# A residual input copied to the output early, and the result added to it by accumulating transfers

## What was changed

In the first stage SyncE, after each load of a group of edges, copies one pair of tiles (512 KB) of `x` to the output, device memory to device memory, on the queue of the other loads. In the last stage nothing loads `x`: VectorE copies the transposed pair from PSUM into `Z`, over the pair that was transposed, and GpSimd issues a transfer that adds it to the output in device memory. GpSimd waits once for all copies before the first of these.

```diff
+            def copy_x(k):
+                if isinstance(k, int) and k >= PAIRS:
+                    rows = slice(PAIRS * 2 * CH, N)
+                    src_ap, dst_ap = (a[rows, :].rearrange("(p g) c -> p (g c)", p=TP // 7) for a in (x, out))
+                else:
+                    src_ap, dst_ap = pair_of(x, k), pair_of(out, k)
+                sp.dma_start(dst_ap, src_ap).then_inc(x_copied, 16)
...
                 if i % 2 == 0:
                     load_edges(2 * k + i // 2 + 1, (i // 2 + 1) % 2, True)
+                    copy_x(2 * k + i // 2)
...
-            def reload_x(k, i, free=True):
-                if free:
-                    sp.wait_ge(zT_ready, k - 1)
-                n, w = added_shape(k)
-                src_ap = pair_of(x, k) if w == 2 * COLS else nodes_of(x, FULL - 1 + k - PAIRS, 0, tail=(k > PAIRS))
-                sp.dma_start(x_place(k)[0:n, 0:w], src_ap).then_inc(x_again[i], 16)
-
-            def store(k):
-                sp.wait_ge(out_ready, k + 1)
-                n, w = added_shape(k)
-                dst_ap = pair_of(out, k) if w == 2 * COLS else nodes_of(out, FULL - 1 + k - PAIRS, 0, tail=(k > PAIRS))
-                sp.dma_start(dst_ap, x_place(k)[0:n, 0:w]).then_inc(out_stored, 16)
...
+            pool.wait_ge(x_copied, 16 * (PAIRS + 1))
+            for k in range(PAIRS + 2):
+                pool.wait_ge(out_ready, k + 1)
+                if k < PAIRS:
+                    dst_ap = pair_of(out, k)
+                else:
+                    dst_ap = nodes_of(out, FULL - 1 + k - PAIRS, 0, tail=(k > PAIRS))
+                pool.dma_start(dst_ap, out_place(k), accum_op=ALU.add).then_inc(out_stored, 16)
+            pool.wait_ge(out_stored, 16 * (PAIRS + 2))
...
-            def finish(k, bank, i, use):
+            def finish(k, bank):
                 n, w = added_shape(k)
-                dve.wait_ge(x_again[i], 16 * (use + 1))
                 dve.wait_ge(zT_ready, k + 1)
-                o = x_place(k)[0:n, 0:w]
                 turned = ps[:, 2 * bank:2 * bank + 2, :].rearrange("p b n -> p (b n)")[0:n, 0:w]
-                nc.vector.tensor_tensor(o, turned, o, ALU.add).then_inc(out_ready, 1)
+                nc.vector.tensor_copy(out_place(k), turned).then_inc(out_ready, 1)
```

More of the change, by code:

```diff
@@ L179, in added_shape, with out_place @@
             return P, 2 * COLS
[L181 to L185, removed]
+        def out_place(k):
+            n, w = added_shape(k)
+            if isinstance(k, int) and k > PAIRS:
+                return work[0:n, 0, 0:w]
+            return Z[0:n, bass.ds(k * 2 * COLS, w)]
         def averaged(i, n=1):
@@ L203, in build_kernel @@
         W3_in = sem("W3_in")
-        x_again = [sem(f"x_again{i}") for i in range(6)]
+        x_copied = sem("x_copied")
         out_stored = sem("out_stored")
@@ L345, in _ @@
                     load_x(AHEAD + 2, 2, True)
+                    copy_x(0)
                 else:
@@ L358, in _ @@
             load_edges(2 * XEND, 0, True)
+            copy_x(2 * XEND - 1)
             park(FULL - 5, 0)
@@ L369, in _ @@
             load_edges(EFULL, 0, True, last=True)
+            copy_x(EFULL - 1)
+            copy_x(PAIRS)
             def load_sums(c, r, free):
@@ L863, in _ @@
                     chain(nc.vector.tensor_tensor(v(SHIFT3), v(T3), v(MS3), ALU.subtract))
-            def finish(k, bank, i, use):
+            def finish(k, bank):
                 n, w = added_shape(k)
-                dve.wait_ge(x_again[i], 16 * (use + 1))
                 dve.wait_ge(zT_ready, k + 1)
-                o = x_place(k)[0:n, 0:w]
                 turned = ps[:, 2 * bank:2 * bank + 2, :].rearrange("p b n -> p (b n)")[0:n, 0:w]
-                nc.vector.tensor_tensor(o, turned, o, ALU.add).then_inc(out_ready, 1)
+                nc.vector.tensor_copy(out_place(k), turned).then_inc(out_ready, 1)
             for k in range(12):
-                finish(k, k % 4, k % 6, k // 6)
+                finish(k, k % 4)
             with dve.Fori(1, PAIRS // 12) as k:
                 for i in range(12):
-                    finish(12 * k + i, i % 4, i % 6, 2 * k + i // 6)
+                    finish(12 * k + i, i % 4)
             for k in range(PAIRS, PAIRS + 2):
-                finish(k, k % 4, k % 6, k // 6)
+                finish(k, k % 4)
         @block.scalar
```

## The computation

```python
def _batchnorm(h, gamma, beta):
    mean = jnp.mean(h, axis=0)
    var = jnp.var(h, axis=0)
    return (h - mean) * jax.lax.rsqrt(var + BN_EPS) * gamma + beta

# edge_index[0] is src, 50000 edges
sums = jax.ops.segment_sum(edge_attr, src, num_segments=N_NODES)
counts = jax.ops.segment_sum(jnp.ones((edge_attr.shape[0],)), src, num_segments=N_NODES)
v_e = sums / jnp.maximum(counts, 1.0)[:, None]
comb = jnp.concatenate([h, v_e, global_attr[batch]], axis=1)   # h = relu(layernorm(x))
out = _batchnorm(jax.nn.relu(comb @ W1 + b1), g1, bt1)
out = _batchnorm(jax.nn.relu(out @ W2 + b2), g2, bt2)
out = _batchnorm(jax.nn.relu(out @ W3 + b3), g3, bt3)
return x + out
```

## The kernel as it stood

| | |
|---|---|
| time, median of 3 (lowest to highest) | 1392.81 us (1389.56 to 1393.04) |
| the profiled execution's own time, and its span | 1387.72 us, 1385.9 us |
| busy, share of the span | PE 73%, DVE 66%, ACT 54%, POOL 53% |
| HBM read, written | 149.28 MB, 98.61 MB |
| chain that ended last | POOL 35%, issue 29%, DMA 19%, PE 9% |

### Profiler output for the unedited kernel

How to read it: one execution, slowest core, us unless ns; L and a number is a source line. 1 busy time by engine, 2 the same in 40 slices (tenths; PEclk the granted TensorE clock), 3 DMA queues, 4 the chain that set the end, 5 groups by cost and what they waited for, 6 DMA issues and landing times.

```text
span 1385.9 us, 23370 instructions
## 1 busy us (share of the span) xinstructions
PE 1008.1 (73%) x4998; PEld 693.6 (50%) x4998; DVE 914.5 (66%) x3262; ACT 746.5 (54%) x1720; POOL 739.9 (53%) x542
## 2 busy tenths in 40 slices
PE   1257568987877798887887984388888788685674
PEld 1135446766656676665665662255555431114553
DVE  4446458777777777777775642276777579895444
ACT  6755447776767767767763221022333268587800
POOL 5004368888888888888888888555555400000000
PEclk9999657566766655656666556699999889796665
DMA  9999845566566566677665443599887610005999
GB/s 373 414 413 396 297 82 102 94 122 103 94 117 105 98 113 131 128 139 153 133 128 86 64 61 18 140 300 293 281 248 243 210 39 1 0 1 216 420 419 394
DMA packets 153756, 248.35 MB, mean 179 GB/s; under 512 B 74300, under 2 KB 75260, under 8 KB 153724
## 3 DMA queue, kind: packets, MB, share of 16 engines
q1 hardware_dynamic: 86012, 182.02, 39.4%
q0 software_dynamic: 57344, 13.22, 16.5%
q10 hardware_dynamic: 10368, 52.72, 9.4%
HBM read 149.28 MB, written 98.61 MB: 179 GB/s over the span
## 4 chain that ended last, share of the span: by engine, by line
POOL 35%; issue 29%; DMA 19%; PE 9%; DVE 5%; ACT 2%; POOLq 1%; ACTq 1%; SPq 0%; DVEq 0%
POOL edge_sums L502 29%; DMA edge_sums<-Z 11%; DMA Z<-in_x_dram 7%; PE ps L1196 7%; POOL work L546 6%; DVE ps L786 1%; DVE Z L570 1%; DVE Z L872 1%; PE ps L1148 1%; DVE vec L821 1%; ACTq L948 1%; ACT Z L1037 1%; ACT Z L910 1%; PE ps L1222 0%; PE ps L1141 0%
## 5 line engine op out<-in xcount | busy, mean ns | idle before, releaser
L502 POOL DMA_INDIRECT edge_sums<-Z x392 | 611.0, 1559 | 251.7 <-issue 194.7
L570 DVE TENSOR_SCALAR_CACHE_REDUCE Z<-Z 128x512 bf16<-128x512 int32 (+3 forms) x392 | 305.7, 783 | 0.1
L1070 PE MATMUL ps<-Z 128*128 128x512 bf16 (+3 forms) x392 | 118.8, 427 | 160.6 <-ACT Z L897 133.7
L1087 PE MATMUL ps<-Z 128*128 128x66 f32 x784 | 226.5, 387 | 4.9 <-ACT Z L904 4.2
L925 ACT ACTIVATE Z<-work,small 128x64 f32<-128x64 f32 (+1 forms) x654 | 226.4, 440 | 0.0
L1088 PE MATMUL ps<-Z 66*128 66x66 f32 x784 | 222.2, 381 | 0.0
L1087 PEld LDWEIGHTS ps<-Z 128*128 128x128 f32 x784 | 186.0, 292 | 20.9 <-ACT Z L904 12.0
L786 DVE BATCH_NORM_STATS2 ps<-Z (+2 forms) x294 | 183.5, 683 | 9.7 <-ACT Z L1037 7.3
L1088 PEld LDWEIGHTS ps<-Z 66*128 66x128 f32 x784 | 188.3, 294 | 0.0
L910 ACT COPY Z<-ps 128x264 f32<-128x264 f32 x98 | 37.4, 381 | 259.9 <-DMA edge_sums<-Z 231.8
L546 POOL TENSOR_TENSOR work<-work,small 128x512 f32<-128x512 f32 x98 | 110.5, 1136 | 119.6 <-DVE small L779 119.6
(11 more groups left out here) (91 smaller groups left out, 1320.8 us busy)
## 6 DMA issues: line engine op xcount, KB each, us to landing
edge_sums<-Z ACTq DMA_DIRECT2D x72, 715.0 KB, 19.3
work<-edge_sums SPq DMA_DIRECT2D x101, 260.0 KB, 3.2
Z<-in_src_dram SPq DMA_DIRECT2D x48, 512.0 KB, 4.6
Z<-edge_sums SPq DMA_DIRECT2D x93, 260.0 KB, 4.0
Z<-in_x_dram SPq DMA_DIRECT2D x46, 512.0 KB, 10.2
out_dram<-Z SPq DMA_DIRECT2D x46, 512.0 KB, 9.7
work<-in_x_dram SPq DMA_DIRECT2D x81, 256.0 KB, 3.2
Z<-in_edge_attr_dram SPq DMA_DIRECT2D x49, 256.0 KB, 5.5
```

What stands on the lines that cost most here:

```text
L502: nc.gpsimd.indirect_dma_start(out=tables[t], out_offset=bass.IndirectOffsetOnAxis(ap=target[b][:, j:j + 1], axis=0), in_=rows[b][:, j * L ...
L570: nc.vector.tensor_scalar(sel[h][:, t, t * P:H * P].rearrange("q (i p) -> q i p", p=P), cols[:, j:H * (h + 1), :], srcf[b][:, j:j + 1], 0. ...
L1070: nc.tensor.matmul(ps[:, h, q], high_mid[b][:, j, :], sel[h][:, t, q], start=(t == 0), stop=(t == H - 1))
L1087: nc.tensor.matmul(o, sums_hm[:, q], W1b_hm, start=True, stop=False)
```

## Measured

Run time went up by 1.6%.

| | before | after |
|---|---|---|
| time, median (lowest to highest) | 1391.18 us (1388.76 to 1393.04) | 1412.64 us (1410.79 to 1415.78) |
| span of the profiled execution | 1385.9 us | 1414.0 us |
| HBM read, written | 149.28 MB, 98.61 MB | 149.28 MB, 124.21 MB |

The kernel became slower: ratio 1.0165, 95% interval 1.0149 to 1.0181 (the two medians alone give 1.0154). The execution profiled after is the longest of its four, so its span stands 28 us above that of before and the medians only 21 us.

The account below looks back on a forecast made before the run. The prediction took the last stage as bound by its transfers and the first as paced by GpSimd. It summed 1392.8 + 5 + 13 = 1411 us, 8 times in 10 between 1360 and 1480.

Parts of the forecast that it names:

- two passes per byte: Last stage: an accumulating transfer costs a load plus a store, 51.2 MB at nearly the old rate, about 130 us with tail.
- Last stage +5: Last stage: x's loads go, but accumulating transfers take two passes per byte, so the time changes by about +5 us.
- First stage +13: First stage: copying 25.6 MB takes about 77 us of all 16 engines, only partly hidden by GpSimd; +13 us expected.
- the other side: Accumulation costs little more than a store, copies fit idle DMA time: last stage drops 35 us, about 1362 us; faster 0.28.

## Afterwards

### Why the prediction was right, and which of its steps missed

Forecast were 1411 us, made of +5 us in the last stage and +13 us in the first. Measured were 1412.6, 21 us above the kernel before by the medians, 23 by the ratio. That the total came out within 2 us is in part luck: the last stage lost more than forecast, the first a little less and elsewhere, and the forecast started from 1392.8 us for the kernel before, whose four executions have a median of 1391.2.

**Main cause.** The copies of `x`, new in a first stage that its scatters pace, cost 11.5 us, and accumulating in the last stage cost 8 us more than loading and storing. The change dropped 25.6 MB of loads from a last stage that is bound by its transfers, and put an equal load back on the same DMA engines: an accumulating transfer took 292 ns for a packet, where the same transfer without the adding took 151 ns. In time of all 16 engines the last stage needed 131.1 us after against 124.7 us before, and 66.7 us with plain stores. So the 58 us that the missing loads saved were more than given back by the adding (64 us).

**The price of two passes per byte: right.** The forecast priced an accumulating transfer at a load plus a store, because it has to read the output too. With the adding left out and all else kept the kernel took 1349.0 us (one execution) instead of 1412.6, and the time per packet halved. The Trainium skill, "Collectives: The Full Stack", section "The bandwidth ceiling: the fold count and why AG ≠ RS ≠ AR", explains the half rate of a reduce-scatter between cores by the add needing two source reads, at a measured ratio of 1.93. The trace agrees in size for a transfer of another kind: 292 / 151 = 1.93 per packet, 131.1 / 66.7 = 1.97 for the stage. That it is the read, and not the adding itself, is not shown here: the profile counts 149.28 MB read from HBM with the adding and without it.

**Last stage +5: a little low, for a reason not forecast.** With all copies moved to layers 2 and 3, where the DMA engines had been idle, the kernel was 8 us slower than before (0.57%, interval 0.37 to 0.76); that is the accumulation alone, with its tail. In the traces of before and after the stage is 10.4 us longer, of which only 3.8 lie ahead of the last packet. The other 6.6 lie behind the last packet: 7.3 us from it to the end, against under 1 us where SyncE issued the stores. With the last wait moved to SyncE this tail was still 4.9 us; with plain stores issued and awaited by SyncE it was under 1 us. The forecast counted a tail within its 130 us, but not one that grows by 6.6.

**First stage +13: right in size, by judgement.** The forecast named the bytes to be copied and the waits for landed rows, but no working led from them to 13 us. With the copies alone added to the kernel before, the time rose by 11.5 us (0.83%, interval 0.50 to 1.16). The forecast of 77 us of all 16 engines for the copies came out at 78. The Trainium skill, "DMA: Bandwidth & Descriptors", section "Issuing engines are not separate DMA queues", says that transfers of all issuing engines end on the same 16 DMA engines and interleave; the traces agree: with copies issued by SyncE, GpSimd's waits for its own scatters to land grew from 35.5 to 40.6 us between 90 and 205 us.

**Where in the first stage: in part not as forecast.** The forecast looked at the middle of the stage, where ScalarE waits for scattered rows to land. These waits did not grow: 73.2 us between 346 and 660 us, 87.9 before. GpSimd there kept its pace of about 1.85 us a scatter, but for two pauses. Rows did land later at the start: by the 25th scatter, near 200 us, the changed kernel was 7.9 us behind the kernel before, and four other kernels with the same early copies 4.4 to 5.9 us. Each half group of scatters waits there for the one before it, and the clearing of the tables keeps the DMA engines at least 0.9 busy until about 165 to 170 us. With the first six of 49 copies moved out of that time this part of the loss was gone. The time was 7 us below the change, but how much of that the move gave back is open: a kernel that kept all its copies, and only had SyncE do the last wait, was 8 us below the change with a tail only 2.4 us shorter. The rest of the loss came mostly in two pauses of GpSimd, at its 114th and 226th scatter, which exist in both kernels (2.1 us together before, 9.0 after; one of 0.5 us with the copies moved to layers 2 and 3). What GpSimd waits for there the profile doesn't name; shown is only that they are longer with copies in the first stage.

**The price of the other side: mis-sized.** The forecast said that without the transfers the last stage would fall to TensorE's pace of some 90 us, read from its busy time of 81 us in the stage before. Compute in the changed kernel needs 60 us, and VectorE and ScalarE, busy throughout from 1286 to 1326 us, set its pace. The transposes, before and after (ns, then first and last start in us):

```profile
L1222 PE MATMUL ps<-ident,Z x391: 272/421/477, 1258.5 to 1374.1; 128*128 128x128 f32 x194, 128*112 128x128 f32 x2
```

```profile
L1216 PE MATMUL ps<-ident,Z x391: 272/273/476, 1276.2 to 1331.3; 128*128 128x128 f32 x194, 128*112 128x128 f32 x2
```

A transpose took 421 ns (median) before. TensorE kept waiting there for VectorE, and that for loads; it was busy for 7.9 of the stage's first 10 us, at a granted clock of 0.83, and behind 1268 us the clock was 0.59 to 0.69, between its two levels and nearer the lower one (1.2 GHz). A transpose took 273 ns after, when no transfer held TensorE up: it was busy for 9.8 of the first 10 us, at 0.79, and behind 1286 us the clock was 1.00, the upper level (2.4 GHz). The busy time of an engine that is kept waiting was read as its need. With plain stores in place of the accumulating transfers the last stage took 81 us (7.3 of them the tail), and 70 us when SyncE issued the stores, not 90. For the case that accumulation is cheap and the copies are free the forecast gave 1362 us. Its own terms, 1392.8 less 35, give 1358, and the kernel with plain stores took 1349 with the cost of the copies still in it.

### What to carry to other kernels

An accumulating transfer is no free add: on DMA engines that were already the limit it cost a little more here than the separate load it replaced (64 us of the engines' time against 58). It may still help where compute, buffers or the issuing queue are the limit, which was not tried. When copying ahead, put the copies where the DMA share is low over the whole window: 25.6 MB cost 11.5 us in a first stage with a share of 0.6 to 0.8, and nothing measurable in layers 2 and 3, where it was 0.03 over most of the time. The busy time of an engine at a low granted clock is no measure of what its stage needs once it no longer waits.

### What the runs showed of the hardware that was not expected

- Behind the last packet of transfers that GpSimd issued, the kernel needed 7.3 us more to end, accumulating or plain, and 4.9 us when SyncE did the waiting; under 1 us for stores issued and awaited by SyncE. Why the 4.9 us remain is open.
- GpSimd pauses at its 114th and its 226th scatter, 112 apart, in both kernels; they lasted 3.1 to 4.4 and 3.5 to 5.2 us in six traces with copies in the first stage, and 0.6 and 1.5 us in the kernel before. Their cause is open.
